# Sink attention: row normalisation on another engine, the third projection and the score products at other places

### What does this kernel compute?

```python
h = _rmsnorm(x, attn_norm_w)
qkv = h @ qkv_w + qkv_b                      # 16 heads, 4 kv heads, DH = 64
q = _apply_rope(q, sin, cos); k = _apply_rope(k, sin, cos)
logits = jnp.einsum('bhqd,bhkd->bhqk', q, k) / math.sqrt(DH)
mask = (j > i) | (i - j > WINDOW)            # WINDOW = 128
logits = jnp.where(mask, -jnp.inf, logits)
lse = jax.nn.logsumexp(logits, axis=-1, keepdims=True)
denom_log = jnp.logaddexp(lse, attn_sink.reshape(1, H, 1, 1))
attn = jnp.exp(logits - denom_log)
y = jnp.einsum('bhqk,bhkd->bhqd', attn, v)
x = x + (y @ proj_w + proj_b)
...                                          # routing and experts follow
```

### Which lines change?

GpSimd normalises the rows of batches 1 to 3 of each half: those of batch 1 after its first rotation and ahead of the residual, those of a later batch ahead of the spreading of scales. VectorE keeps batch 0. The transposes of the normalised rows go from step 4 to step 8. The third projection (`EARLY - 1` is 2) goes from step 31 to behind the last `mix`, and its addition from step 33 into the next batch's `rope`. In odd steps `score` stands ahead of `turn` and waits for the row maxima itself.

```diff
-        NEXT_NORM, NEXT_TURN = 1, 4
+        NEXT_TURN = 8
...
                         if tail is not None:
+                            if k == 1:
+                                add_proj(tail, EARLY - 1)
...
-                        if n > 2 * PAIRS and n % PAIRS == 1 and n // PAIRS - 2 < EARLY:
+                        if n > 2 * PAIRS and n % PAIRS == 1 and n // PAIRS - 2 < EARLY - 1:
                             add_proj(b, n // PAIRS - 2)
...
-                        if n == NEXT_NORM and not last:
-                            rows_norm(b + 1)
...
                 pairs(NB - 1, True)
+                add_proj(NB - 1, EARLY - 1)
...
+                def rows_norm(b):
+                    pool.wait_ge(hT_turned, b)
+                    blks = slice(b * BPS, (b + 1) * BPS)
+                    pool.tensor_tensor(hn[:, :, :], g.x[:, blks, :],
+                                       g.stat.mean[:, blks].unsqueeze(2).broadcast_to([P, BPS, D]), ALU.subtract).then_inc(centred, 1)
+                    pool.wait_ge(centred, b + 1)
+                    pool.tensor_tensor(hn[:, :, :], hn[:, :, :],
+                                       g.stat.rr[:, blks].unsqueeze(2).broadcast_to([P, BPS, D]), ALU.mult).then_inc(normed, 1)
+
                 rotate(0)
+                rows_norm(1)
                 residual(pool, g, c.row("proj_b"), u_made)
                 for b in range(NB - 1):
+                    if b:
+                        rows_norm(b + 1)
                     spread_scales(b)
                     rotate(b + 1)
...
                     pe.wait_ge(normed, b + 1)
                     if b:
                         pe.wait_ge(hT_ready, b)
+                    if b > 1:
+                        pe.wait_ge(added, (b - 1) * (EARLY + 1))
...
                     if j:
                         pe.wait_ge(yT_ready, b * NH + j)
+                    elif b + 1 < NB:
+                        pe.wait_ge(hT_ready, b + 2)
...
                     for n in range(NP + 2):
-                        if n < NP:
+                        if n % 2 == 0 and n < NP:
                             turn(n)
                         if n % 2 and n // 2 + 2 < NM:
+                            pe.wait_ge(maxed, b * NP + n + 1)
                             score(n // 2 + 2)
+                        if n % 2 and n < NP:
+                            turn(n)
...
                         if n == NP + 1:
                             mix(NM - 1)
+                            project(b, EARLY - 1)
...
-                            if j == 4:
+                            if j == 4 and n // PAIRS < EARLY:
                                 project(b, n // PAIRS - 1)
```

### What does the profiler show before the change?

How to read it: one execution, slowest core, us unless ns; L and a number is a source line. 1 busy time by engine, 2 the same in 40 slices (tenths; PEclk the granted TensorE clock), 3 DMA queues, 4 the chain that set the end, 5 groups by cost and what they waited for, 6 DMA issues and landing times. The chain is left out here.

```text
span 1654.9 us, 30995 instructions
## 1 busy us (share of the span) xinstructions
PE 1199.2 (72%) x9043; PEld 818.8 (49%) x9044; DVE 1078.9 (65%) x3914; ACT 783.1 (47%) x2297; POOL 663.5 (40%) x746
## 2 busy tenths in 40 slices
PE   2799999982688707878797775798999972778500
PEld 1475757562366503646464543575767661456300
DVE  4778787867655437786868645777787858455322
ACT  0555555552544305857576631656464642444200
POOL 0714141400377457474734002523223200677475
PEclk9798989995699958989898987899989985799755
DMA  3500000000134711010100000000000000244622
GB/s 106 195 2 1 2 1 2 2 2 26 33 96 100 76 27 26 14 27 14 26 14 14 1 0 1 1 2 2 2 1 1 2 27 0 64 99 93 60 53 65
DMA packets 59901, 52.91 MB, mean 32 GB/s; under 512 B 13427, under 2 KB 51957, under 8 KB 59765
## 3 DMA queue, kind: packets, MB, share of 16 engines
q0 software_dynamic: 10240, 20.99, 8.0%
q1 hardware_dynamic: 47588, 29.16, 6.0%
q10 hardware_dynamic: 1936, 1.07, 0.2%
HBM read 33.36 MB, written 15.73 MB: 30 GB/s over the span
## 5 line engine op out<-in xcount | busy, mean ns | idle before, releaser
L650 ACT ACTIVATE f_probs<-f_probs,f_neg_max 128x256 f32<-128x256 f32 (+1 forms) x512 | 238.8, 470 | 7.2 <-DVE f_neg_max L518 7.2
L1134 POOL DMA_INDIRECT f_tile_rows<-rows,f_tile_tokens x192 | 184.1, 959 | 51.6 <-issue 50.5
L518 DVE CUSTOM_DVE_ANT_0 f_probs<-bank,const_bf 128x256 f32<-128x256 f32 (+1 forms) x512 | 174.2, 386 | 40.2 <-PE bank L777 37.6
L794 PE MATMUL bank<-const,f_probs 128*128 128x128 f32 x896 | 162.9, 301 | 32.7 <-ACT f_probs L650 29.3
L614 POOL COPY f_spread<-f_scale 128x1024 f32<-128x1024 f32 x32 | 33.4, 1042 | 373.3 <-DVE f_scale L550 373.3
L528 DVE COPY f_probs_T<-bank 128x512 f32<-128x512 f32 (+1 forms) x192 | 119.2, 621 | 45.0 <-PE bank L813 41.3
L1218 DVE COPY f_tile_actT<-bank 128x128 f32<-128x128 f32 x192 | 56.0, 292 | 137.6 <-PE bank L1182 135.6
L794 PEld LDWEIGHTS bank<-const,f_probs 128*128 128x128 f32 x896 | 102.2, 149 | 74.6 <-ACT f_probs L650 48.7
L1177 PE MATMUL bank<-w_up,f_tile_rowsT 128*128 x384 | 134.7, 434 | 0.1
L813 PE MATMUL bank<-f_probs_T,f_v 128*64 128x128 f32 x1792 | 129.4, 287 | 0.0
L1202 ACT ACTIVATE f_tile_rowsT<-bank,col 128x128 f32<-128x128 f32 x192 | 70.6, 368 | 121.3 <-PE bank L1170 119.2
(11 more groups left out here) (286 smaller groups left out, 3006.4 us busy)
## 6 DMA issues: line engine op xcount, KB each, us to landing
expert_rows<-f_tile_y SPq DMA_DIRECT2D x192, 64.0 KB
w_up<-in_L_ffn_W_up SPq DMA_DIRECT2D x2, 2048.0 KB, 12.4
f_tile_rows<-rows,f_tile_tokens POOLq DMA_INDIRECT x192, 2.8
rows<-f_rms_rows SPq DMA_DIRECT2D x8, 256.0 KB, 2.6
l_own_a<-l_dup SPq DMA_DIRECT2D x16, 128.0 KB, 2.4
l_fetched_rows<-expert_rows,l_slots POOLq DMA_INDIRECT x64, 2.5
f_c_rows<-expert_rows,route_slot POOLq DMA_INDIRECT x64, 2.5
out_dram<-x SPq DMA_DIRECT2D x1, 1024.0 KB, 5.1
```

The lines of the kernel that those rows point to most:

```text
L518: last = dve.tensor_tensor_reduce(out=probs[:, n % 4, h, 0:w], in0=scores[n % 4][:, h * w:(h + 1) * w], in1=mask, scale=-1.0, scalar=3.0e3 ...
L650: last = act.activation(probs[:, n % 4, h, 0:w], probs[:, n % 4, h, 0:w], ACT.Exp, scale=-1.0, bias=neg[:, blk, col:col + 1], accum_out=su ...
L794: last = pe.transpose(turned[n % 2][:, at:at + P], probs[:, n % 4, h, j * P:(j + 1) * P], ident)
L1134: pool.indirect_dma_start(out=rows[:, j, :], out_offset=None, in_=g.rows_dram, in_offset=bass.IndirectOffsetOnAxis(ap=idx[:, j:j + 1], axi ...
```

### How fast was the old version?

| | |
|---|---|
| median of 3 runs | 1654.72 us |
| the profiled execution | 1656.69 us, its span 1654.9 us |
| TensorE matmul busy | 1199.2 us (72%) |
| VectorE busy | 1078.9 us (65%) |
| ScalarE busy | 783.1 us (47%) |
| GpSimd busy | 663.5 us (40%) |
| mean granted TensorE clock | 0.854 of full speed |

### What did the forecast say?

TensorE was taken to bound most of the sink attention. Normalising 7 us plus score order 4 us, projection about 0, less 2 us for GpSimd, gave 9 us less: 1654.7 to about 1646 us, range 1635 to 1657 us.

### Faster or slower?

Change in run time: -1.2%.

The changed kernel took 1638.01 us in the median (1635.77 to 1639.96, 4 runs), the kernel before 1655.92 us beside it (1653.57 to 1659.06): a ratio of 0.9883, 95% interval 0.9869 to 0.9897. That is 17.9 us less by the medians, where the forecast said 9 us less; the time lies inside its range of 1635 to 1657 us. The profiled span went from 1654.9 to 1637.0 us.

What follows compares the result with a forecast made beforehand.

Steps and rivals of the forecast that it cites:

- The twelve score products fill the wait, 4 us: Ahead of an odd step's transposes, score products fill the wait for probabilities: a quarter of 17.6 us, 4 us won.
- Only the idle and slow time around a batch's start can be won: Sink attention: TensorE is full in stride; only 3.7 us idle a batch and lower-clock work at its start can be won.
- Normalising off VectorE, 7 us: At batch starts, two normalising operations leave VectorE; TensorE's wait on that chain shortens perhaps 1.2 us a batch, about 7 us.
- The third projection, 0: The 16-matmul projection moves behind the last products with v, where TensorE is full, so about 0.
- GpSimd's residual costs 1 us in each half: Residual starts some 2.5 us later, so VectorE's small sums can meet two GpSimd operations; charged 1 us each time, 2 us.
- the bad case: In both halves small sums meet two long GpSimd operations and transposes wait as before: 4 to 5 us twice, 1657 us.

### Why the direction was right and the size half of what it was

**The main cause** is the order of score products and transposes. With that order alone in the kernel before, it took 1639.95 us against 1654.34 us, 14.4 us less. With the order put back in the changed kernel and everything else left changed, it took 1658.03 us against the same 1654.34 us, so that the whole gain was gone. The forecast gave this part 4 us and gave 7 us to the normalising; it had the smaller term for the larger cause. That the measured 1638.01 us still fell inside the range of 1635 to 1657 us doesn't bear out the sum.

**"The twelve score products fill the wait, 4 us."** The sign was right; this is the term that was mis-sized. It was taken as a quarter of the wait of TensorE for the probabilities, and that wait did not shrink at all: 29.3 us before, 30.6 us in the changed kernel. The matmuls' busy time shrank instead, from 1199.2 to 1182.1 us. Most of the time was won where the forecast looked, at the start of the batches: in the six stretches from one batch to the next, 11.1 of 15.7 us came off there, with less time at the lower clock, 20.5 us less, worth at most 10.2 us. The forecast named the lower clock but put no term on it. The start of the second batch is an example. In the kernel before, the transposes stopped for 0.33, 0.27 and 0.60 us between 145 and 150 us while the clock was low, and it stayed low for 10.2 us; in the changed kernel TensorE waited 0.86 and 0.81 us, then ran from 146 to 151 us without a gap, and the low stretch lasted 3.4 us. That the short gaps prolonged the low stretch fits these rows, which are of one execution each; no run varied the gaps alone. TensorE at the start of the second batch, windows of the kernel before, then of the changed kernel (length; busy time of PE, PEld, DVE, ACT, POOL; granted clock; DMA share; GB/s):

```profile
142.00:147.00 5.00, 3.00 (x42) 1.83 (x35) 5.00 (x22) 3.97 (x17) 4.84 (x4) 0.80 0.00 0
147.00:152.00 5.00, 4.14 (x30) 2.56 (x29) 3.98 (x21) 2.18 (x12) 0.00 (x0) 0.50 0.00 0
152.00:157.00 5.00, 4.77 (x40) 2.79 (x39) 2.41 (x13) 3.79 (x14) 0.00 (x0) 0.68 0.02 5
```

```profile
141.00:146.00 5.00, 2.52 (x40) 1.45 (x34) 4.84 (x29) 4.00 (x17) 4.88 (x5) 0.96 0.00 0
146.00:151.00 5.00, 5.00 (x51) 3.28 (x52) 3.27 (x16) 3.58 (x20) 1.97 (x2) 0.70 0.00 0
151.00:156.00 5.00, 4.24 (x46) 2.81 (x46) 4.50 (x23) 4.18 (x16) 0.21 (x1) 1.00 0.02 5
```

**"Only the idle and slow time around a batch's start can be won."** This step failed for the changed kernel. The forecast read 18.00 busy us of 18.00 as a floor. But a full timeline holds changeovers: two groups of four transposes take 0.59 us each when other kinds of matmul stand around them, and 1.02 us together when they stand side by side. That is 0.53 us in a block of 14.54 us, in 16 blocks 8.5 us where no wait takes it back; the second halves of the batches got 5.2 us shorter in the six stretches. A kernel with the scores ahead and the transposes kept apart shows that the gain does not need this: its intervals in full stride stayed as before, yet it took 1641.50 us against 1657.50 us, 16.0 us less, with TensorE's idle time in the six stretches down from 36.6 to 28.6 us. With the transposes side by side but the scores behind them, the same matmuls took 1770.88 us against 1657.50 us, 19.0 us a block. So of the two parts of the order, the scores ahead of the odd transposes are the one that both fast kernels share; in the one that kept the transposes apart the products with v had moved too. Joined transposes alone are neither needed nor enough.

**"Normalising off VectorE, 7 us."** The size was about right: with it back on VectorE the changed kernel took 1643.25 us, 5 to 9 us more. The way was not the one forecast, so this is in part luck. The forecast let TensorE's wait on VectorE shrink; with the normalising back, TensorE's idle time in the six stretches rose by only 1.1 us and its busy time by 4.4 us, with 56.0 in place of 46.3 us at 1.2 GHz. And it paid only with the new order: with the old order and everything else changed, the kernel took 1658.03 us, 3.7 us more than before.

**"The third projection, 0."** Not settled: with it put back the kernel took 1639.49 us, 1.5 us more by the medians and 5 us by the ratios, with intervals that touch.

**"GpSimd's residual costs 1 us in each half."** The mechanism was right, and the sum of 2 us near. Small operations of VectorE were held for 2.34 and 4.48 us by two operations of GpSimd, where one had held them for 4.52 us. TensorE's wait behind them grew from 3.71 to 4.43 us in the first half and from 3.24 to 5.19 us in the second, 2.7 us in all. By comparison with the kernel that has the normalising back on VectorE, the stretch of the first batch as a whole is 1.0 and 0.7 us longer, not the 4 to 5 us of the bad case. The Trainium skill ("SBUF — State Buffer", section "Who interferes with whom") says that a VectorE instruction with two SBUF inputs contends with a GpSimd instruction that reads SBUF, and that a `tensor_scalar` can do so as well through its two-port modes. The trace agrees on both kinds: the 2.34 us are a sum of two SBUF tensors, which takes 0.17 us elsewhere, and the 4.48 us a `tensor_scalar` with one, which takes 0.17 us elsewhere too, while the row maxima beside them, which read a PSUM bank and one constant, kept their 0.42 us.

The sum of 9 us was thus right in sign and low by a factor of two, because the order's term was 4 us where the order alone measured 14.4 us.

### What carries over to other kernels?

A busy share of 100% on TensorE is a share of a timeline with its changeovers: before it is taken as a floor, compare how long a group of matmuls takes by what stands around it, and count how often the kind changes in a loop. Where the clock falls at the start of each batch, give the slow time a term of its own, and look for gaps inside the slow stretch as well as before it. A place where time can be won and the price of winning it are two steps: here the place was right and the price was too low. And test the parts of an order one by one, since two of them that look alike can be worth 16 us less and 113 us more.

### What did the runs show of the hardware that was not expected?

Four 128x128 float32 transposes took 0.59 us from their start to the next matmul when other kinds stood on both sides of them, and eight in a row 1.02 us, 0.51 us for four. A VectorE `tensor_scalar` on 128x16 values with a single SBUF input, 0.17 us alone, lasted 4.48 us beside a GpSimd operation of 4.52 us, in the first half of the changed kernel; so it is not only sums of two SBUF tensors that are held. And with the transposes joined and the score products behind them, the same matmuls had TensorE idle before the transposes for 132.2 us, where it was 32.7 us.
